# Graph network kernel: an earlier end of the key stage, comparisons over five target blocks in two slots, and all degree products ahead of the perceptron's transpositions

### Which function is being tuned?

```python
def _L0_gnn_ref(node_feats, edge_feats, src, dst, eps, W1, b1, ...):
    msg = node_feats[src] + edge_feats
    agg_sum = jax.ops.segment_sum(msg, dst, num_segments=N)
    deg = jax.ops.segment_sum(jnp.ones((src.shape[0],)), dst, num_segments=N)
    agg_mean = agg_sum / jnp.maximum(deg, 1.0)[:, None]
    h = (1.0 + eps[0]) * node_feats + agg_mean
    h = relu(_batchnorm(h @ W1 + b1, gamma1, beta1))
    h = relu(_batchnorm(h @ W2 + b2, gamma2, beta2))
    return h
...
def _cheb_conv(x, W, b, row, col, norm, num_nodes):   # norm = -dinv[row] * dinv[col]
    Tx0 = x
    out = Tx0 @ W[0]
    Tx1 = _propagate(Tx0, row, col, norm, num_nodes)
    out = out + Tx1 @ W[1]
    for k in range(2, W.shape[0]):
        Tx2 = 2.0 * _propagate(Tx1, row, col, norm, num_nodes) - Tx0
        out = out + Tx2 @ W[k]
        Tx0, Tx1 = (Tx1, Tx2)
    return out + b
...
h = relu(_layernorm(x))
x = x + _L0_gnn_ref(h, edge_attr_64, src, dst, ...)
h = relu(_layernorm(x))
x = x + _L1_gnn_ref(h, edge_index, ...)      # three _cheb_conv, each with a relu
```

### Which lines change?

The key stage no longer waits for the feature and target loads that it issued for the first two tiles (only the general path, which is not taken on these inputs, waits for them). Groups cover 5 blocks, so a tile has 5 groups instead of 7. Two slots, each with two PSUM banks, replace three slots of one bank; the slot alternates from group to group, so it depends on the tile's parity too. The seven chunks of the previous tile are spread over five groups (1, 1, 2, 1, 2). In the perceptron all degree products are issued before the first transposition.

```diff
-GW = 4
+GW = 5
 GROUPS = [(w, min(GW, WT - w)) for w in range(0, WT, GW)]
...
-GSLOT = [g % 3 for g in range(NG - 1)] + [1]
-GSTART = 4
-SUMS, TURN, TBANKS, FEATS = 3, 4, 2, 7
+GSLOTS, GBANKS = 2, 2
+SUMS, TURN, TBANKS, FEATS = 6, 4, 2, 7
...
             sp.wait_ge(key_stored, 16 * WROWS)
-            for landed in (q.feats_in0, q.feats_in1):
-                sp.wait_ge(landed, 16 * len(FC))
...
                 pool.wait_ge(gathered[j], 16)
-            for landed in (q.dk_in0, q.dk_in1):
-                pool.wait_ge(landed, 16 * len(FC))
...
+def chunks_at(g, count):
+
+    return range(g * count // NG, (g + 1) * count // NG)
...
+    def slot_of(odd, g):
+
+        return (odd + g) % GSLOTS
...
-            dve.wait_ge(q.groups_used, i * NG + (last_in_slot(g) + 1 + GSTART))
-            compare(om[GSLOT[g]], b.mT, at, wn, b.iotaM[:, :])
-            compare(ol[GSLOT[g]], b.lT, at, wn, b.iotaR[:, :]).then_inc(q.groups_made, 1)
+            dve.wait_ge(q.groups_used, i * NG + (g + 1))
+            compare(om[slot], b.mT, at, wn, b.iotaM[:, :])
+            compare(ol[slot], b.lT, at, wn, b.iotaR[:, :]).then_inc(q.groups_made, 1)
...
+                if joins and g == 2:
+                    join_sums(nc, s, b, dve, i - 2, q)
                 if joins and g == 3:
-                    join_sums(nc, s, b, dve, i - 2, q)
+                    join_features(nc, s, b, dve, i - 2, odd, q)
                 if joins and g == 4:
-                    join_features(nc, s, b, dve, i - 2, odd, q)
-                if joins and g == 5:
                     mean_of(nc, s, b, dve, i - 2, odd, q)
...
-            pe.wait_ge(q.bt_made, i * NG + (last_in_slot(g) + 1 + GSTART))
+            pe.wait_ge(q.bt_made, i * NG + (g + 1))
             pe.wait_ge(q.groups_made, i * NG + (g + 1))
...
             for g in range(NG):
-                group(j + 1, g)
-                if g < s.NCH:
-                    sum_and_turn(nc, s, b, pe, j, g, q)
+                group(j + 1, odd, g)
+                for n in chunks_at(g, s.NCH):
+                    sum_and_turn(nc, s, b, pe, j, n, q)
                 if g == 3:
                     features(j + 1, odd, pair)
...
-            degrees(0)
-            degrees(1)
+            for n in range(NCH):
+                degrees(n)
+
             def linear_1(n):
...
                 if n:
                     linear_1(n - 1)
-                if n + 2 < NCH:
-                    degrees(n + 2)
```

More of the change, by code:

```diff
@@ L133, in place @@
         ("om0", P, s.M * n0, F16), ("om1", P, s.M * n0, F16), ("ol0", P, P * n0, F16), ("ol1", P, P * n0, F16),
-        ("om2", P, s.M * n0, F16), ("ol2", P, P * n0, F16), ("oe", P, FN * FB, F32),
+        ("oe", P, FN * FB, F32),
         ("stageh", T, s.HW, F32), ("stagef0", T, D, F32), ("stagef1", T, D, F32), ("rdeg", T, 2, F32),
@@ L137, in place @@
     c_at = (c_at + 63) // 64 * 64
-    run(digits, digits + 6 * T * n0 * 2, [
+    run(digits, digits + 4 * T * n0 * 2, [
         ("osrc", P, G * T, F16), ("geni", P, 2, I32), ("gen", P, 4, F32), ("genr", P, G, F32),
@@ L464, in last_user @@
     return n - slots if n >= slots else max(c for c in range(count) if c % slots == n) - count
-def last_in_slot(g):
-    same = [c for c in range(NG) if GSLOT[c] == GSLOT[g]]
-    return max([c for c in same if c < g], default=max(same) - NG)
+def chunks_at(g, count):
+    return range(g * count // NG, (g + 1) * count // NG)
 def sum_and_turn(nc, s, b, pe, i, n, q):
@@ L478, in sum_and_turn @@
     if n == 0:
-        pe.wait_ge(q.bt_made, (i + 1) * NG + GSTART)
+        pe.wait_ge(q.bt_made, (i + 1) * NG + GSLOTS)
         pe.wait_ge(q.sums_staged, i + 1)
@@ L496, in start_counts @@
     act.sem_inc(q.c_stored, TBANKS)
-    act.sem_inc(q.bt_made, GSTART)
+    act.sem_inc(q.bt_made, GSLOTS)
     act.sem_inc(q.sums_staged, 1)
@@ L592, in sorted_counts @@
     N, G, D, E, M = s.N, s.G, s.D, s.E, s.M
-    om, ol = (b.om0, b.om1, b.om2), (b.ol0, b.ol1, b.ol2)
+    om, ol = (b.om0, b.om1), (b.ol0, b.ol1)
     fx, dk = (b.fx0, b.fx1), (b.dk0, b.dk1)
@@ L596, in sorted_counts @@
     NF = len(FC)
-    assert G % 2 and s.NCH <= NG
+    assert G % 2 and NG % 2
+    def slot_of(odd, g):
+        return (odd + g) % GSLOTS
     def by_pairs(engine, step):
@@ L629, in compare, with group @@
                 tiles3(iota, 2).unsqueeze(1).broadcast_to([P, pairs, rows, 2]), ALU.is_equal)
-        def group(i, g):
+        def group(i, odd, g):
             w0, wn = GROUPS[g]
-            at = i * (HALF * WT) + w0 * HALF
-            dve.wait_ge(q.groups_used, i * NG + (last_in_slot(g) + 1 + GSTART))
-            compare(om[GSLOT[g]], b.mT, at, wn, b.iotaM[:, :])
-            compare(ol[GSLOT[g]], b.lT, at, wn, b.iotaR[:, :]).then_inc(q.groups_made, 1)
+            at, slot = i * (HALF * WT) + w0 * HALF, slot_of(odd, g)
+            dve.wait_ge(q.groups_used, i * NG + (g + 1))
+            compare(om[slot], b.mT, at, wn, b.iotaM[:, :])
+            compare(ol[slot], b.lT, at, wn, b.iotaR[:, :]).then_inc(q.groups_made, 1)
         def targets(i, odd, pair):
@@ L656, in tile @@
             for g in range(NG):
-                group(i, g)
+                group(i, odd, g)
                 if g == 0:
@@ L682, in tensor, with group @@
     def tensor(pe):
-        pe.sem_inc(q.groups_used, GSTART)
+        pe.sem_inc(q.groups_used, GSLOTS)
         pe.sem_inc(q.feats_used, 2)
-        def group(i, g):
-            pe.wait_ge(q.bt_made, i * NG + (last_in_slot(g) + 1 + GSTART))
+        def group(i, odd, g):
+            pe.wait_ge(q.bt_made, i * NG + (g + 1))
             pe.wait_ge(q.groups_made, i * NG + (g + 1))
+            slot = slot_of(odd, g)
             for w in range(GROUPS[g][1]):
-                at = GSLOT[g] * BANK + w * P
-                o_m = tiles3(om[GSLOT[g]][:, w * M * HALF:(w + 1) * M * HALF], HALF)
-                o_l = tiles3(ol[GSLOT[g]][:, w * P * HALF:(w + 1) * P * HALF], HALF)
+                at = slot * GBANKS * BANK + w * P
+                o_m = tiles3(om[slot][:, w * M * HALF:(w + 1) * M * HALF], HALF)
+                o_l = tiles3(ol[slot][:, w * P * HALF:(w + 1) * P * HALF], HALF)
                 for h in range(HALF):
@@ L714, in tensor @@
         for g in range(NG):
-            group(0, g)
+            group(0, 0, g)
             if g == 3:
@@ L734, in scalar, with move_group @@
     def scalar(act):
-        def move_group(i, g):
+        def move_group(i, odd, g):
             w0, wn = GROUPS[g]
-            act.wait_ge(q.groups_used, i * NG + (g + 1 + GSTART))
-            at = GSLOT[g] * BANK
+            act.wait_ge(q.groups_used, i * NG + (g + 1 + GSLOTS))
+            at = slot_of(odd, g) * GBANKS * BANK
             counts = b.ps[0:T, at:at + wn * P].rearrange("p (w m) -> p w m", m=P)[:, :, 0:M]
@@ L745, in next_tile @@
             for g in range(NG):
-                move_group(j + 1, g)
-                if g < s.NCH:
-                    store_turned(nc, s, b, act, j, g, q)
+                move_group(j + 1, 1 - odd, g)
+                for n in chunks_at(g, s.NCH):
+                    store_turned(nc, s, b, act, j, n, q)
                 if g == 1:
                     stage_features(nc, s, b, act, j, odd, q)
-                if g == 5 and not first:
+                if g == 4 and not first:
                     store_mean(nc, s, b, act, j - 1, 1 - odd, q)
@@ L756, in scalar @@
         for g in range(NG):
-            move_group(0, g)
+            move_group(0, 0, g)
         next_tile(0, 0, True)
@@ L775, in counts_phase @@
     fast = sorted_counts(nc, s, b, A, q)
-    slow = general_counts(nc, s, b, A, counts_sems(sem, "_any"))
+    slow = general_counts(nc, s, b, A, counts_sems(sem, "_any"), q)
     def either(engine, one, other):
@@ L804, in _, with general_counts @@
             either(act, fast.scalar, slow.scalar)
-def general_counts(nc, s, b, A, q):
+def general_counts(nc, s, b, A, q, ahead):
     N, G, D, E = s.N, s.G, s.D, s.E
@@ L836, in load @@
             sp.dma_start(b.gfx[0:rows, :], A.edge_attr[ds(at, rows), :]).then_inc(q.feats_in0, 16)
+        for landed in (ahead.feats_in0, ahead.feats_in1):
+            sp.wait_ge(landed, 16 * len(FC))
         steps(sp, Step(load))
     def gpsimd(pool):
+        for landed in (ahead.dk_in0, ahead.dk_in1):
+            pool.wait_ge(landed, 16 * len(FC))
         nc.gpsimd.memset(b.zeros[:, :], 0.0).then_inc(q.zeros_set, 1)
```

### What does the profiler show before the change?

The page is one execution under the profiler, slowest core; times in us unless marked ns, Lnnn a source line. Parts: engine busy times, 40 slices in busy tenths (PEclk is TensorE's granted clock), DMA queues, the critical chain, the costliest instruction groups (busy, mean ns, idle before and its releaser), DMA issues. The chain is left out here.

```text
span 1062.5 us, 26557 instructions
## 1 busy us (share of the span) xinstructions
PE 889.0 (84%) x9002; PEld 581.1 (55%) x9002; DVE 696.1 (66%) x1785; ACT 314.6 (30%) x772; POOL 91.9 (9%) x181
## 2 busy tenths in 40 slices
PE   2148778787876696699999999999999999999994
PEld 2137677676765554545545556555555555545552
DVE  4758988999995126766656646666656466666653
ACT  0425766666665044311011013111111311101110
POOL 2411221212110400100000000000000000000000
PEclk9999999999999556799999998999999989999997
DMA  6444544545450210000000000000000000000001
GB/s 205 112 125 122 154 128 117 165 120 162 118 163 9 74 26 6 31 2 1 1 1 0 0 1 1 0 0 1 0 0 0 1 0 0 0 1 0 0 30 30
DMA packets 37835, 50.66 MB, mean 48 GB/s; under 512 B 19327, under 2 KB 24000, under 8 KB 37777
## 3 DMA queue, kind: packets, MB, share of 16 engines
q1 hardware_dynamic: 24927, 44.13, 13.4%
q10 hardware_dynamic: 8338, 4.39, 1.5%
q0 software_dynamic: 4512, 1.51, 1.0%
HBM read 42.62 MB, written 7.39 MB: 47 GB/s over the span
## 5 line engine op out<-in xcount | busy, mean ns | idle before, releaser
L1288 PE MATMUL ps<-C,vs 125*128 125x500 f16 (+1 forms) x2625 | 519.5, 355 | 0.9 <-DVE vs L1471 0.9
L1288 PEld LDWEIGHTS ps<-C,vs 125*128 125x128 f16 x2625 | 243.4, 98 | 246.6 <-issue 8.4
L1373 ACT ACTIVATE other<-ps 64x250 f32<-64x250 f32 (+1 forms) x195 | 71.4, 366 | 485.1 <-PE ps L1288 476.1
L1401 DVE TENSOR_TENSOR sum<-ps,other 64x250 f32<-64x250 f32 (+1 forms) x195 | 79.0, 405 | 148.9 <-ACT other L1373 145.3
L695 PE MATMUL ps<-om,ol 128*128 128x125 f16 x1250 | 105.5, 225 | 67.0 <-DVE ol L625 66.1
L625 DVE TENSOR_TENSOR om<-mT,iotaM 128x1000 f16<-128x1000 f16 (+1 forms) x175 | 107.5, 614 | 31.6 <-PE ps L695 19.5
L742 ACT ACTIVATE C<-ps 125x500 f32 (+3 forms) x175 | 98.9, 566 | 97.2 <-PE ps L695 96.8
L695 PEld LDWEIGHTS ps<-om,ol 128*128 128x128 f16 x1250 | 80.5, 100 | 80.0 <-ACT C L742 63.8
L625 DVE TENSOR_TENSOR ol<-lT,iotaR 128x1024 f16<-128x1024 f16 (+1 forms) x175 | 109.4, 625 | 0.0
L510 ACT ACTIVATE C<-ps 125x500 f32 (+3 forms) x175 | 94.0, 540 | 11.2 <-PE ps L489 11.0
L483 PE MATMUL ps<-hs,C 125*128 125x129 f16 x625 | 70.9, 224 | 5.0 <-ACT stageh L517 4.2
(11 more groups left out here) (178 smaller groups left out, 711.3 us busy)
## 6 DMA issues: line engine op xcount, KB each, us to landing
fx<-in_edge_attr_dram SPq DMA_DIRECT2D x50, 352.0 KB, 3.5
fx<-in_edge_attr_dram SPq DMA_DIRECT2D x25, 384.0 KB, 3.9
fx<-in_edge_attr_dram SPq DMA_DIRECT2D x25, 320.0 KB, 3.5
key_dram<-keyf SPq DMA_DIRECT2D x4, 512.0 KB, 9.1
key_dram<-keyf ACTq DMA_DIRECT2D x4, 512.0 KB, 8.8
dk<-in_dst_dram POOLq DMA_DIRECT2D x50, 5.5 KB, 2.9
xa<-in_x_dram SPq DMA_DIRECT2D x1, 781.2 KB
h_dram<-xca SPq DMA_DIRECT2D x1, 781.2 KB
```

Of the source, the lines that this page charges most:

```text
L1288: last = nc.tensor.matmul(ps[:, at:at + kn * T], source[:, k * 2 * D:(k + 1) * 2 * D], b.C[:, k * s.NP + k0 * T:k * s.NP + (k0 + kn) * T], ...
L1373: last = nc.scalar.activation(other[n % 2][to_row:to_row + D, 0:w], ps[row:row + D, at + k * T:at + k * T + w], ACT.Copy)
L1401: last = nc.vector.tensor_tensor(total[n % 2][row:row + D, 0:w], ps[row:row + D, at + k * T:at + k * T + w], other[n % 2][row:row + D, 0:w ...
```

### What were the times without the change?

| | |
|---|---|
| time, median of 3 runs | 1057.77 us (1056.0 to 1063.07) |
| profiled execution: time, span | 1064.17 us, 1062.5 us |
| busy over the span | TensorE 889.0, VectorE 696.1, ScalarE 314.6, GpSimd 91.9 us |
| 72 to 345 us (counts): busy | TensorE 209.25, VectorE 241.91, ScalarE 175.90 of 273 us; granted clock 0.98 |
| 361 to 392 us (perceptron, transpositions and first layer) | TensorE 31.00, VectorE 6.10, ScalarE 8.46 of 31 us; granted clock 0.50 |
| 434 to 1062 us (Chebyshev) | TensorE 601.53, VectorE 378.91 of 628 us; granted clock 0.97 |

### What was predicted before the run?

Each of three places has its own bound, VectorE in the count stage; TensorE idles before the perceptron's first transposition. Savings of 7.5 (key stage) + 21 (count stage) + 10 (perceptron) = 38.5 us give 1019 us, range 1006 to 1037.

### Did it help?

Change in run time: -3.7%.

The kernel after takes 1021.01 us (median of 4 runs, 1019.45 to 1022.49) and the kernel before 1060.42 us in the runs beside it (4 runs, 1056.0 to 1065.09). The ratio is 0.9628 with a 95% interval of 0.9578 to 0.9677, so the change saves 39.4 us of the medians. The profiled executions, 1064.17 and 1020.89 us, have spans of 1062.5 and 1019.2 us, 43.3 us apart: the one before was 3.7 us above its median, the one after stood at its own.

The account below looks back on a forecast made before the run.

Parts of the forecast that it names:

- The prediction had 21 us for it: Count stage: 0.95 us a tile, 24 us in 25 tiles, counted as 21 for waits that come back while TensorE is slow.
- Fixed cost of a comparison: Count stage: 0.13 us a block and 0.075 fixed; 14 comparisons a tile take 7.55 us, 10 larger ones 7.25; 0.3 saved.
- The wait for the slot: Count stage: the small group waits for its slot, 12.4 us in 19 tiles, 0.65 each; no steady wait after the change.
- its layout of the tile: Count stage after: tightest is a tile's second group, following the feature products by about 0.3 us; no steady wait found.
- the prediction's two terms: Count stage: 0.3 us from fewer, larger comparisons and 0.65 from the slot wait, 0.95 us a tile, 24 us in 25 tiles.
- the prediction's way to the other side: Count stage: with two slots the engines wait in turn, 2.5 us more a tile, about 1080 us; slower by over 1%: 0.03.
- The key stage: 7.5 us forecast: End of key stage: flag-to-comparison gap taken as load wait; 2 to 2.5 us remain, count stage starts about 7.5 us sooner.
- No wait for the loads came back later: Count stage: features are first needed almost 8 us after its start, so little of the load wait should come back.
- The perceptron: 10 us forecast: Before the first transposition: about 12 us of degree products go ahead into 10 us idle, overrunning by 1.7; 10 us saved.
- The Chebyshev rounds are unchanged: Chebyshev rounds, the largest part of the kernel: no change in time expected, no term in the sum.

### Why was the prediction right, and where its steps missed?

**The main cause is the count stage, which became 20.1 us shorter (281.4 to 261.3 us).** It was shown by leaving this stage alone: with the key stage and the perceptron changed and the groups as before it took 281.4 us, and the whole kernel 1047.8 us against 1021.0. The prediction had 21 us for it. VectorE bounds it, with 250.9 us busy of 281.4 before and 243.0 of 261.5 after. The gain has three parts that add up to 20.4 us: less waiting for a free slot (11.8 us), fewer fixed costs (about 5 us), and a loop that turns without a pause (3.6 us).

**Fixed cost of a comparison.** The prediction took 0.13 us a block and 0.075 us fixed, hence 7.25 us a tile for ten comparisons where fourteen took 7.55. The trace after shows 1.47 us a pair, 7.35 us a tile. 0.2 us of the 0.3 forecast came, about 5 us in 25 tiles. The Trainium skill says in "VectorE: DVE Perf Modes", section "The TRN2 errata — SBUF-src ops pay a fixed extra latency per instruction", that many small tiles pay this latency for each tile and a large one pays it once. The trace agrees in kind: four comparisons fewer a tile, over the same elements, save 0.2 us.

**The wait for the slot.** The prediction had a wait of 0.65 us a tile, blamed it on the group of one block, and expected none in the steady tile after. VectorE's waits for TensorE fell from 19.5 to 7.7 us, which is 0.47 us a tile. The wait was not there because the group was small. With groups of 4, 4, 4, 4, 3, 3, 3 blocks, and so no group of one, VectorE waited 39.2 us for TensorE instead of 19.4, and the kernel took 1061.1 us instead of 1047.8. What counts is how much VectorE has to do between the group whose products stand behind the feature products on TensorE (1.54 us) and the group that needs its slot again. In the kernel before this is one pair of comparisons over 4 blocks, 1.19 us, and the wait is 0.49 us; over 3 blocks it is 0.93 us, with a wait of 0.90; after, it is a pair over 5, 1.47 us, with a wait of 0.23. In the last case the prediction saw 0.3 us to spare, so its layout of the tile was 0.5 us off there; the place was named rightly, and the loss is 6 us in 25 tiles.

**A part of that wait was the clock.** In the kernel before, the same wait is 2.0 us in two of the nineteen tiles over which the prediction took its average, and 0.49 in the others: 0.65 us was no steady wait, and its excess over 0.49 is these two tiles. One of them, from VectorE's timeline, and its surroundings by stretch (granted clock third from the end):

```profile
171.64 0.29 DVE L625 TENSOR_TENSOR om<-mT,iotaM 128x250 f16<-128x250 f16 x1 [0.49 <-PE ps L695]
...
184.01 0.29 DVE L625 TENSOR_TENSOR om<-mT,iotaM 128x250 f16<-128x250 f16 x1 [2.06 <-PE ps L695]
```
```profile
178.00:188.00 10.00, 8.36 (x169) 7.57 (x167) 7.93 (x20) 5.48 (x13) 1.17 (x3) 0.83 0.24 63
```

The 88 feature products took 2.61 us in that tile, not 1.54, and the granted clock was 0.83 on average in a stretch where its two levels are 1.00 and 0.50 (2.4 and 1.2 GHz). It fell in a tile in which TensorE had, as in every tile, waited several times for VectorE, 0.7 to 0.9 us each. After the first few tiles the kernel before has two such tiles, the one with groups of 4, 4, 4, 4, 3, 3, 3 has eight, groups of 4 in two slots have every second one, and five groups have none: the granted clock is 1.00 on average over the stage. Denser work on TensorE and the steadier clock go together here; that the one makes the other is what these traces suggest, and no run separated them. At 1.5 us for each such tile this is some 3 of the 11.8 us.

**A part that was not in the sum: the loop's turn.** Two tiles make one turn of the loop, and before the change every second tile was 0.33 us longer (10.80 against 10.47 us), 3.6 us in eleven turns. VectorE's first comparison after the turn shows 0.24 us of idle time for which nothing but issue is named:

```profile
216.48 0.68 DVE L625 TENSOR_TENSOR om<-mT,iotaM 128x1000 f16<-128x1000 f16 x1 [0.24 <-issue]
```

After, each tile takes 9.92 us, with no such mark; why it went was not tested. So of the 24 us that the prediction's two terms give (it counted 21) 16.8 came, and this part made up for much of the rest.

**That two slots could cost more than they save** was the prediction's way to the other side, at about 1080 us. It is real: groups of 4 in two slots took 1076.7 us, with a count stage of 308.4 us. With groups of 5 in the same two slots that stage took 261.3 us.

**The key stage: 7.5 us forecast, 3.7 measured.** The prediction took the 9.95 us of idle time between VectorE's flag and the first comparison for a wait for loads, with 2 to 2.5 us left over for leaving the stage. The idle time that was left is 4.69 us in the profiled execution, and 6.1 to 6.3 us in others where the flag came sooner: the remainder is the term that was mis-sized. SyncE issues eight feature loads in this stage, and the stage cannot end while it does (its timeline, before and then after):

```profile
46.32 10.04 SPq L585 DMA_DIRECT2D fx<-in_edge_attr_dram  x8
```
```profile
46.08 10.42 SPq L579 DMA_DIRECT2D fx<-in_edge_attr_dram  x8
```

It is done at 56.4 us before and at 56.5 after, so 4.3 of the 9.95 us were issuing, which the change leaves in place. From there to the first comparison it took 5.6 us before and 1.8 after, and this difference is what the change saved, less 0.1 us. With four of the loads issued one stage later the idle time was 2.98 us, the first comparison came 2.8 us sooner, and the kernel took 1016.95 us, 4.1 us less. No wait for the loads came back later, as forecast.

**The perceptron: 10 us forecast, 8.9 measured.** The place and the reason were right. The first transposition of h stands 0.54 us behind VectorE's first instruction on h in the kernel before (360.41 to 360.95, its line below) and 3.1 us behind it in the kernel after (336.62 to 339.72):

```profile
360.41 2.66 DVE L1154 SCALAR_TENSOR_TENSOR hc<-hc,ep,agg 125x256 f32<-125x256 f32 x7 [14.96 <-DMA hc<-h_dram]
```

So the degree products delay the first transposition by 2.6 us rather than 1.7; 1.4 us of it is a wait of TensorE for its own issue in the middle of them. From the first transposition on, 11.5 us are saved. With the products put back among the chunks the kernel took 1029.2 us, 8.2 us more. In the other kernels with all products first this part took 82.4 to 84.1 us instead of 81.5, so the size of the saving moves by some 2.5 us.

**"The Chebyshev rounds are unchanged": wrong by 10.6 us in the profiled executions (616.7 to 606.1 us).** Their program is the same, but it stands elsewhere. VectorE's program became shorter in the count stage, and at the turn of the loop over rounds VectorE no longer waits for its own issue: 8.1 us in three waits before, 0.6 after. A second wait of 4.6 us, a few instructions further on, went too. With 32 instructions that are never executed put in front of it, these waits were 8.4 and 4.6 us again, the Chebyshev part 613.8 us instead of 606.1, and the kernel 1027.6 us instead of 1021.0. So about 6.6 us of the whole gain come from where code stands. The Trainium skill, "Runtime: NRT & Kernel Launch", section "Instruction fetch mechanics", states that most engines hold 512 instructions, refilled in blocks of 256, and that a taken branch to a block that an engine does not hold has to fetch it first. This case agrees in what it can show: waits of 2.6 to 2.9 us at the first instruction after the turn, and 39 packets on the instruction queue against 23. The last 3 us of the 10.6 are not explained by this: TensorE was busy for 601.7 us in this part before, for 597.2 us in the kernel that kept the old groups and has the same waits, and for 596.0 us after. They seem to belong to the profiled execution before, which was 3.7 us slower than its median; no run looked into them.

So the total was met partly by luck. 3.8 us too much for the key stage and 1.1 for the perceptron stand against 6.6 us and more of the Chebyshev part that nobody had counted, and within the count stage the loop's turn made up for savings that did not come.

### What carries over to other kernels?

When a buffer is short, look for the one consumer step that stands behind something long (here the feature products) and ask how much the producer has to do until it needs that slot again. Here larger groups replaced a slot (two slots: 308.4 us with groups of 4, 261.3 with groups of 5), and smaller ones cost 16 us even with three. An average wait can hide two kinds of tile, so look at the single waits before naming a cause. A stage that ends for all engines at once cannot end while one of them still issues, so taking a wait away leaves the time in which loads are issued. And when two kernels differ in a part that nobody changed, compare idle time that is put down to "issue" and the packets of the instruction queue before calling it noise.

### What did the runs show of the hardware that was not expected?

- Thirty-two VectorE instructions that are never executed made the kernel 6.6 us slower (1021.0 to 1027.6 us), by moving a loop that comes later: 8.4 us of waits for issue at its turn against 0.6.
- With seven groups to a tile TensorE's granted clock fell for a few microseconds again and again: the mean over the count stage was 1.00 with five groups, 0.98 with seven groups in three slots (0.95 with the sizes 4, 4, 4, 4, 3, 3, 3) and 0.93 with seven in two, and each tile hit by it was about 1.5 us longer.
- Issuing eight feature loads of about 350 KB each kept SyncE busy for 10.4 us (46.08 to 56.50 us), 1.3 us a load.
